# A first table of twelve full tiles, made from seven images' counts, beside the last image's router

## The edit

Two tables take the place of one. The first counts only seven images and lists twelve tiles that are full by those counts (`is_ge` with the count less 128); SyncE loads the first six of them as soon as it stands and the rows of seven images are scattered. To make it, image 6's router moves from the last causal stage into the last window stage, and the first table's steps take its place in VectorE's groups of the causal stage. The last image's router is cut into pieces that stand between the first tiles; its scatter comes behind the first pair's. The second table, over all counts less the twelve tiles taken, is made in three pieces behind the first three pairs, and SyncE waits for it and the last scatter before it loads rows of tile 12. The weight ring and the read-back buffer move behind the attention's buffers in `R`. The two results of a pair go to one PSUM bank and are copied out by one instruction.

```diff
+EARLY = 12
-        w1_ring = [R[:, j * W1:(j + 1) * W1] for j in range(WRING)]
+        w1_ring = [R[:, at + j * W1:at + (j + 1) * W1] for j in range(WRING)]
# sync
             sp.wait_ge(s("e_tiles"), 1)
             load_weights(0, 0)
-            sp.wait_ge(s("scattered"), 64 * B)
+            sp.wait_ge(s("scattered"), 64 * (B - 1))
...
-            for t in range(4):
+            for t in range(WRING):
                 rows_ahead(t, t)
+            for t in range(WRING):
+                load_weights(t + WRING, t, lambda: sp.wait_ge(s("f_y"), t + 1))
+
+            sp.wait_ge(s("e_tiles"), 2)
+            sp.wait_ge(s("scattered"), 64 * B)
+            for t in range(EARLY - WRING, WRING + 4):
+                rows_ahead(t, t % WRING)
# gpsimd
             c_root("h", B - 1)
-            c_scatter(B - 1)
...
-            with pool.Fori(0, NSORT // 2) as n:
+            f_body(0, True)
+            c_scatter(B - 1)
+            with pool.Fori(1, NSORT // 2) as n:
                 f_body(n, True)
# scalar, last window stage, and after the last causal stage
                 if i + 1 == B:
+                    squares("h", i - 1)
                     c_raw(i)
-                    squares("h", i - 1)
                     heads()
+                    router(i - 1)
                     run(steps)
...
-            squares("h", B - 1)
-            m_head(B - 1)
-            router(B - 1)
             for t in range(2):
                 f_rows(t, t)
+            squares("h", B - 1)
             for t in range(2):
                 f_silu(t, t)
             for t in range(2, 4):
                 f_rows(t, t)
+            m_head(B - 1)
+            router(B - 1)
# vector, last window stage
                 if i + 1 == B:
+                    m_rows(i - 1)
                     for t in range(2):
                         rotate(i, t)
-                    m_rows(i - 1)
+                    highest_logit(i - 1)
                     run(split)
+                    probabilities(i - 1)
+                    highest()
+                    strike()
+                    masks(i - 1)
+                    earlier(i - 1)
                     run(copies)
# vector, last causal stage
-                if i >= 1:
+                if i + 1 == B:
+                    between[0].append(lambda: weights(m))
+                    between[1].append(lambda: sorted_rows(m))
+                    for k, steps in zip(range(3, 8), first_table):
+                        between[k].append(steps)
+                elif i >= 1:
                     between[1].append(lambda: highest_logit(m))
...
+            def first_full():
+                dve.wait_ge(s("zeroed"), 16 * (B + 1))
+                elink(nc.vector.tensor_scalar(counts[:, 0, :], TOTAL, -float(P), None, ALU.add))
+                tiles_of(ALU.is_ge)
...
+            first_table = [first_full, first_sums, first_blocks, lambda: entered(0, EARLY), first_done]
...
# vector, after the last causal stage
             causal_sums(B - 1)
-            m_rows(B - 1)
-            highest_logit(B - 1)
...
             for t in range(2):
                 f_place(t, t, 0)
+            m_rows(B - 1)
             for t in range(2):
                 f_mult(t, t)
             for t in range(2, 4):
                 f_place(t, t, 0)
+            highest_logit(B - 1)
+            probabilities(B - 1)
+            highest()
+            strike()
+            masks(B - 1)
+            earlier(B - 1)
...
-                        dve.wait_ge(s("f_y"), t + r + 1)
-                        nc.vector.tensor_copy(y_f[:, r, :], (M0, M1)[r][:, 0:C]).then_inc(s("f_yc"), 1)
-            f_body(0, True, True)
+                    dve.wait_ge(s("f_y"), t + 2)
+                    nc.vector.tensor_copy(y_f[:, :, :], two(M0[:, 0:2 * C])).then_inc(s("f_yc"), 2)
+                    run(after.get(j, []))
+            f_body(0, True, True, {0: [lambda: weights(B - 1), lambda: sorted_rows(B - 1)]},
+                   {0: [rest_sums], 2: [rest_blocks], 4: [rest_done]})
# tensor, last window stage, last causal stage, and after it
                     m_head(i - 1)
+                    logits(i - 1)
                     transpose_qk(pe, CAUSAL, i, n1=3)
...
-                if i >= 1:
+                if i + 1 == B:
+                    extra[0] = lambda: ranks(i - 1)
+                elif i >= 1:
                     extra[1] = lambda: logits(i - 1)
                     extra[(10, "transposed")] = lambda: ranks(i - 1)
...
-            m_head(B - 1)
-            logits(B - 1)
-            ranks(B - 1)
-            nc.tensor.matmul(T1[:, 0:E1], cstb("ones"), before_all[:, NT, :], start=True, stop=True).then_inc(s("e_pos"), 1)
...
+            m_head(B - 1)
+            pe.wait_ge(s("c_u"), nth_square("h", B - 1))
...
+                    run(mixed.get(j, []))
                     if more or j + 2 < TURN:
                         pe.wait_ge(s("f_xTc"), t + 4)
                         f_gate_up(t + 2, j + 2, n)
...
+                    run(behind.get(j, []))
                     pe.wait_ge(s("f_yc"), t + 2)
                     f_down(t, j)
-            turns(pe, NSORT // TURN, f_body)
+            f_body(0, True, {0: [lambda: logits(B - 1)]}, {0: [lambda: ranks(B - 1)]})
+            turns(pe, NSORT // TURN, f_body, first=1)
```

More of the change, by code:

```diff
@@ L78 @@
 NCF = _lay(CF, [("ident", P), ("iota_slot", CAP), ("iota_tok", P), ("cos", 2 * HD), ("sin", 2 * HD),
-                ("tiles", 16), ("sorted", NSORT), ("half", 2), ("neg", 6), ("back", 1), ("place", NT + 2), ("experts", E1), ("spread", P), ("regions", E1), ("limit", 2)])
+                ("tiles", 16), ("sorted", NSORT), ("half", 2), ("neg", 6), ("back", 1), ("place", NT + 2), ("experts", E1), ("spread", P), ("regions", E1), ("limit", 2), ("upto", E1 * E1)])
 NCB = _lay(CB, [("identb", P), ("tri", P), ("ones", P), ("mask_n", 4 * KW0), ("mask_w", 512),
@@ L108, in constants @@
     put(f, CF, "limit", 2 * TOK + np.arange(2)[None, :] * P + p[:, None])
+    e = np.arange(E1)
+    put(f, CF, "upto", np.tile((e[None, :] <= e[:, None]).reshape(1, -1), (P, 1)))
     put(f, CF, "spread", (p[:, None] % 32 == HD) & (p[:, None] // 32 == p[None] // 32))
@@ L340, in build @@
         mT = R[:, at:at + KC * 2 * P].rearrange("p (k t) -> p k t", k=KC)[0:KP, :, :]
-        assert at + KC * 2 * P <= low[0]
+        at += KC * 2 * P
+        assert at <= low[0]
+        w1_ring = [R[:, at + j * W1:at + (j + 1) * W1] for j in range(WRING)]
+        at += WRING * W1
+        y_back = R[:, at:at + 2 * NT * C].rearrange("p (k n c) -> p k n c", k=2, n=NT)
+        assert at + 2 * NT * C <= RALL - 4 * FF
         rope_c = xs_words[:, 0:15 * HD].rearrange("p (h e) -> p h e", e=HD)
@@ L365, in build @@
         tile_n = sb("tile_n", [P, NSORT])
+        early = sb("early", [P, E1 + 2])
+        ahead_by = sb("ahead_by", [P, E1])
         h1 = R[:, RALL - 4 * FF:RALL].rearrange("p (r f) -> p r f", r=4)
-        y_back = R[:, WRING * W1:WRING * W1 + 2 * NT * C].rearrange("p (k n c) -> p k n c", k=2, n=NT)
         BK = [ctx.enter_context(nc.psum_tensor(f"bank{j}", [P, 512], F32)) for j in range(8)]
@@ L372, in build @@
         LOGITS, RANKS = M1[:, 2 * C:2 * C + 2 * E1], M1[:, 2 * C + 2 * E1:2 * C + 4 * E1]
+        TOTAL = M1[:, 2 * C + 4 * E1:2 * C + 5 * E1]
         def score_bank(a, u):
@@ L428, in build @@
                   "c_logits", "c_negmax", "c_expl", "c_pool", "c_masks", "c_rank", "c_slots", "c_done", "w_var", "w_rstd", "w_xn", "w_xT", "w_xTc", "c_raw", "m_xT", "m_xTc",
-                  "e_pos", "e_link", "e_tiles", "scattered", "zeroed", "f_place", "f_go", "e_empty", "g_link", "g_out", "stored",
+                  "e_link", "e_tiles", "scattered", "zeroed", "f_place", "f_go", "e_empty", "g_link", "g_out", "stored",
                   "back0", "back1", "back2", "back3"):
@@ L962, in rows_ahead, with f_body @@
                 load_rows(t + WRING, j, lambda: (sp.wait_ge(s("f_xT"), t + 1), sp.wait_ge(s("f_place"), t + 1)))
-            for t in range(4):
+            for t in range(WRING):
                 rows_ahead(t, t)
-            def f_body(n, more):
-                for j in range(0, TURN, 2):
+            for t in range(WRING):
[4 more added lines that the diff above has]
+                rows_ahead(t, t % WRING)
+            def f_body(n, more, j0=0):
+                for j in range(j0, TURN, 2):
                     for r in range(2):
@@ L974, in f_body @@
                             load_weights(t + WRING, (j + r) % WRING, lambda: sp.wait_ge(s("f_y"), t + 1))
-            turns(sp, NSORT // TURN, f_body)
+            f_body(0, True, WRING)
+            turns(sp, NSORT // TURN, f_body, first=1)
             for r in range(2):
@@ L1193, in c_causal @@
                     before[3] = lambda: squares("u", i + 1)
-                if i >= 1:
+                if 1 <= i < B - 1:
                     before[4] = lambda: router(i - 1)
@@ L1248, in _ @@
             nc.vector.memset(before_all[:, 0, :], 0.0)
```

(76 more changed lines are left out.)

## The computation

```python
def block2(x):                                   # 8 images of 256 tokens, 192 channels
    x = x + L1_conv(ln_c(x))                     # window attention
    t = ln_t(x)
    h = t + attention(rms_norm(t, norm1_w))      # causal, 12 heads, per image
    x2d = rms_norm(h, norm2_w).reshape(2048, 192)
    probs = softmax(x2d @ w_router)              # 16 experts
    vals, idx = top_k(probs, 2)
    combine = sum(one_hot(idx, 16) * (vals / sum(vals))[..., None])
    moe = 0
    for e in range(16):
        gate, up = split(x2d @ w_gate_up[e])     # 192 -> 2 x 384
        moe = moe + combine[:, e:e+1] * ((silu(gate) * up) @ w_down[e])
    return x + (h + moe)
```

## Baseline

| | |
|---|---|
| median of 3 runs | 1266.11 us |
| profiled execution, its own time | 1268.68 us |
| its span in the trace | 1266.9 us |
| busy: PE / DVE / ACT / POOL | 1035.6 / 738.9 / 488.2 / 321.6 us |
| granted TensorE clock, mean | 0.939 |
| in_ffn_w loads | 48, 864 KB each, 5.5 us from issue to landing (median) |
| sorted_x rows loads | 48, 129 KB each |

### Profiler output for the unedited kernel

How to read it: one execution, slowest core, us unless ns; L and a number is a source line. 1 busy time by engine, 2 the same in 40 slices (tenths; PEclk the granted TensorE clock), 3 DMA queues, 4 the chain that set the end, 5 groups by cost and what they waited for, 6 DMA issues and landing times.

```text
span 1266.9 us, 26138 instructions
## 1 busy us (share of the span) xinstructions
PE 1035.6 (82%) x9573; PEld 803.9 (63%) x9573; DVE 738.9 (58%) x2299; ACT 488.2 (39%) x1221; POOL 321.6 (25%) x516
## 2 busy tenths in 40 slices
PE   4899999999998799776787887788877745899992
PEld 3677776777776355565575666566655535888882
DVE  6586686686584144255767776768677653233334
ACT  1453453453452122042555455555456421112210
POOL 0000000000000820364636455354110121222222
PEclk8999999999998899887999999999998767999996
DMA  9052152242243999000000000000000006888885
GB/s 351 18 142 88 53 141 82 59 141 77 64 141 114 291 418 376 13 1 1 1 2 1 18 1 19 1 19 8 11 18 1 18 22 236 288 292 284 301 288 168
DMA packets 69040, 144.61 MB, mean 114 GB/s; under 512 B 4896, under 2 KB 55360, under 8 KB 66656
## 3 DMA queue, kind: packets, MB, share of 16 engines
q1 hardware_dynamic: 64352, 132.75, 31.6%
q0 software_dynamic: 4608, 10.79, 2.6%
HBM read 97.22 MB, written 46.30 MB: 113 GB/s over the span
## 4 chain that ended last, share of the span: by engine, by line
PE 37%; DVE 26%; issue 22%; ACT 6%; POOL 5%; DMA 4%; another core or an unknown queue 1%; POOLq 0%; DVEq 0%; ACTq 0%; SPq 0%
DVE neg_max L705 5%; PE bank L1769 4%; PE bank L560 3%; PE bank L605 3%; PE bank L627 3%; PE bank L799 3%; PE bank L1906 3%; PE bank L669 2%; PE bank L1797 2%; DVE R L678 2%; POOL sorted_x L1052 2%; PE bank L806 2%; DMA R<-in_ffn_gu 2%; POOL token_y L1083 2%; ACT R L734 2%
## 5 line engine op out<-in xcount | busy, mean ns | idle before, releaser
L734 ACT ACTIVATE R<-bank,neg_max 128x128 f32<-128x128 f32 (+2 forms) x576 | 189.1, 404 | 143.0 <-DVE neg_max L705 142.9
L1040 POOL TENSOR_SCALAR R<-cf,ids_rel 128x128 bf16<-128x128 f32 x256 | 169.4, 678 | 0.3
L605 PE MATMUL bank<-cf,R 128*128 128x128 f32 x864 | 136.5, 282 | 27.8 <-ACT R L743 14.4
L705 DVE TENSOR_REDUCE neg_max<-bank 128x2 f32<-128x352 f32 (+2 forms) x216 | 129.9, 609 | 33.5 <-PE bank L588 28.0
L605 PEld LDWEIGHTS bank<-cf,R 128*128 128x128 f32 x864 | 96.7, 144 | 45.6 <-ACT R L734 31.0
L992 POOL TENSOR_TENSOR rstd<-mean_var,cf 128x2 f32<-128x2 f32 x24 | 4.7, 194 | 461.5 <-DVE mean_var L862 461.5
L757 ACT ACTIVATE R<-bank 128x1024 bf16<-128x1024 bf16 x72 | 70.5, 1021 | 77.6 <-PE bank L560 77.2
L1769 PE MATMUL bank<-R 64*116 64x256 f32 (+1 forms) x512 | 97.9, 400 | 0.0
L560 PE MATMUL bank<-cb,R 128*128 128x128 bf16 x1008 | 70.7, 234 | 27.2 <-DVE R L545 27.1
L560 PEld LDWEIGHTS bank<-cb,R 128*128 128x128 bf16 x1008 | 65.3, 106 | 35.3 <-DVE R L545 26.0
L1684 DVE TENSOR_TENSOR R<-R,bank 128x384 f32<-128x384 f32 x48 | 26.6, 554 | 104.0 <-ACT R L1218 98.7
(11 more groups left out here) (250 smaller groups left out, 1942.1 us busy)
## 6 DMA issues: line engine op xcount, KB each, us to landing
R<-in_ffn_w SPq DMA_DIRECT2D x48, 864.0 KB, 5.5
sorted_x<-cmp SPq DMA_DIRECT2D x8, 4128.0 KB, 16.4
R<-in_ffn_gu SPq DMA_DIRECT2D x16, 1392.0 KB, 18.9
R<-in_ffn_dn SPq DMA_DIRECT2D x16, 768.0 KB, 16.3
xs_words<-sorted_x SPq DMA_DIRECT2D x48, 129.0 KB
R<-token_y SPq DMA_DIRECT2D x8, 384.0 KB, 6.6
rows<-R SPq DMA_DIRECT2D x8, 224.0 KB, 2.3
out_x<-x_all SPq DMA_DIRECT2D x16, 96.0 KB, 2.5
```

The costliest lines, as they stand in the source:

```text
L605: ins = nc.tensor.transpose(PT[u % 2][:, at + g * P:at + (g + 1) * P], probs[:, u % 3, g * kw + c0:g * kw + c0 + P], ident)
L705: nc.vector.tensor_reduce(neg_max[:, u % 4, 0:g], score_bank(a, u)[:, 0:g * kw].rearrange("p (g k) -> p g k", g=g), AX, ALU.max, negate=Tr ...
L734: ins = nc.scalar.activation(probs[:, u % 3, g * kw:(g + 1) * kw], score_bank(a, u)[:, g * kw:(g + 1) * kw], ACT.Exp, bias=neg_max[:, u % ...
L1040: ins = nc.gpsimd.tensor_scalar(comb_s[:, t, j, :], cst("iota_tok"), ids_rel[:, j:j + 1], None, ALU.is_equal)
```

## On the chip

The edit saved 1.3% of the run time.

The changed kernel takes 1250.7 us, the median of 4 runs (1249.4 to 1255.44), against 1266.66 us for the kernel before beside it: a ratio of 0.9874, 95% interval 0.9846 to 0.9902. It is 16 us faster.

The account below looks back on a forecast made before the run. Latency, not an engine, was taken to bound the kernel where the change acts. Terms: -23 + 4.5 + 3 + 1 - 2 = -16.5, or 1249 us; it predicted 1248 us, range 1238 to 1259.

Parts of the forecast that it names:

- Saved: 23 us forecast: From last projection to first down projection: 21 us instead of 44.4, so 23 us saved.
- I put the first down projection at 21 us after the projection: After the last image's projection: 21 us against 44.4, with router matmuls, two activation-table loads and ranks wait among first two pairs.
- Window stage: +4.5 forecast: Image 6's rows wait behind scatters, rotation follows them, router's logits and masks join: last attention delayed 4 to 5 us.
- the router's logits and masks: In the window stage: they join the rows and rotation, within the 4 to 5 us delay of the last attention.
- Last causal stage: +3 forecast: Inside the last attention VectorE gets about 7.5 us of slots and first table instead of 3 of router: another 3.
- The change leaves this loop as it is: Loop of tile pairs: unchanged, 23 further pairs taking 169.8 us to the last down projection, 7.4 a pair.
- a second table of +1: The second table of tiles costs perhaps 1 us.
- tiles loaded ahead -2: The first three pairs, loaded ahead, give back about 2 us.
- The way to slower that the prediction named: First tiles: half clock, logits and ranks waits put first down projection 40 us after projection; 1268 us; slower 0.04.

## Afterwards

### Why the prediction held, and which of its terms did not

The main cause is the one forecast: latency was taken off TensorE's path. Between the last attention's projection and the first down projection (there is one for each of the 24 pairs of tiles) TensorE used to wait for the last image's router, then for the table, then for the first weights and rows; now it takes tiles at once. That stretch fell from 44.4 to 13.1 us. Both halves of the change are needed for it. With the router put whole ahead of the tiles again, tables and early loads kept, it is 25.1 us and the kernel 11 us slower than the changed one; with the loads held back until that projection, the router left among the tiles, it is 23.2 us and the kernel 9 us slower. Either half alone leaves 5 to 7 of the 16 us.

**Saved: 23 us forecast, 31.3 measured.** The term that was mis-sized is "I put the first down projection at 21 us after the projection"; it came at 13.1. The prediction does not divide its 21 us. A start 2 us behind the projection and the 12.9 us that the first pairs took before make 15 of them, so some 6 us stood for the router's matmuls, two activation-table loads and the wait for the router's ranks (each token's place in its expert's region). None of that lengthened the path: from its first gate and up matmul to the first down projection the changed kernel took 12.2 us with the router's pieces among them. The granted clock was 1.00 in the whole stretch and the first 24 gate and up matmuls took 2.94 us against 4.54 before; the masks that the ranks need stood 0.8 us before TensorE had done the second pair's gate and up. Where a gap was left ahead of the tiles, the clock was lower: with the loads held, TensorE idled 6.9 us and the first 24 matmuls took 5.50 us at a granted clock of 0.55. The Trainium skill, "TensorE: Matmul & The Clock Gate", section "Part 1: The HAM clock gate", says that the array drops to half rate when it idles and comes back with work; these two traces agree, with the levels 1.2 and 2.4 GHz as 0.50 and 1.00 of the granted clock. The two extra activation-table loads, 1.28 us each, stood where ScalarE had nothing that TensorE waited for. The Trainium skill, "ScalarE activation tables: per-element evaluation and per-set limits", section "What a function is on this engine", gives 1283 ns for one; the trace agrees. Against the two other kernels with the old code in this stretch (46.1 and 47.8 us instead of 44.4) the saving is larger still, 33.0 and 34.7 us.

**Window stage: +4.5 forecast, +4.2 measured.** The mechanism was as described: the normalized rows of image 6, the last but one, wait behind the scatters, VectorE idles 5.1 us, and the rotation follows. (GpSimd had `rstd` ready at 994.7 us; the last 0.7 us are the wait for a scatter to land.) The rotation starts 7.0 us after the add of image 6's projection, against 2.4 before: these 4.6 us are the whole delay, and the router's logits and masks, which were to join in, add nothing that shows. That the rotation could go first, into that gap, was not tried.

**Last causal stage: +3 forecast, +1.4 measured, which understates it.** The 21.7 us of the kernel before come from a trace in which the granted clock was 0.89 in this stage and the last projection took 2.93 us. In two further kernels with the same attention, one with another tile order and one with only the weight ring moved, the stage took 19.9 us at a clock of 1.00; against these the changed kernel's 23.15 us, at 0.93, are +3.25, about what was forecast. The weight stream beside the stage's end cost some 0.7 us: with the loads held the stage took 22.5 us (one trace), in four kernels that load early 23.15.

**Loop and end: -1 forecast (a second table of +1, tiles loaded ahead -2), +8.8 measured.** This step failed in sign: "The change leaves this loop as it is" did not hold. The order of SyncE's first loads, the copy of the results, the place of the weight ring and the order of the tiles had all changed, and the first two cost; what the second table costs by itself was not measured. SyncE issues six loads of rows ahead of the weights of tile 6, and the last of these rows wait for VectorE, so the weights leave some 4 us after their slot is free; down projections 1 to 6 took 3.2 us more, and with the weights issued first they took 38.7 us, as before the change. But then the pairs behind took 1.8 us more, and the kernel's time, 1247.3 us, cannot be told from that of the changed kernel. The joined copy of a pair's results waits until both earlier scatters have landed; this costs 2.5 us behind the last down projection, where the kernel with two copies took 24.8 us to the end instead of 27.3, and by the paces of one trace each (7.83 us a pair joined, 7.72 with two copies, 7.63 before the change) about 2 us in the loop. What remains of the pace, 1.4 us over 16 pairs, is little more than the scatter of the loops with the old copies (7.63 to 7.70, or 1.1 us), and stays open. The new place of the weight ring did not cost, and the order of the tiles does not seem to: the ring alone moved in the kernel before, or its tiles alone put in an order in which still fewer neighbours share an expert, left the time unchanged (ratio 1.0, within 0.0017).

That the forecast of 1248 us was so near the 1250.7 is luck: 8.3 us too little saving and 7.9 us too little cost nearly cancelled. The direction and the mechanism of the gain were right; its size and the cost in the loop were not. The way to slower that the prediction named, TensorE at the half clock and waiting for the router's ranks so that the first down projection comes 40 us after the attention's projection, did not come about: neither the half clock nor that wait was there.

### What to carry to other kernels

A serial tail of small steps, here a router, a table and first loads, can be taken off the path if part of its answer is known early: twelve tiles that are full by seven of eight counts cannot be changed by the last. Cut every one of the waits: here the router or the loads, put back alone, moved the start by 10 to 12 us. And read a stage that a change "leaves as it is" for its joined waits and for the order in which one queue issues: a wait for both of two things, or loads that stand behind loads not yet allowed, can give time back.

### What was not expected of the hardware

- Weight loads at 279 GB/s beside the last 10 us of the attention went with a causal stage some 0.7 us longer, no more (22.5 us without them in one trace, 23.15 with them in four kernels).
- A queue's median time from issue to landing went from 5.4 to 6.5 us with only the ring's place altered and to 6.7 with only the tile order altered, at the same time of the kernel and nearly the same pace; it says nothing of the stream's rate.
- Directly behind the attention's projection the first pair of tiles ran at the full clock; behind a gap of 6.9 us its first matmuls met the half clock (5.50 us instead of 2.94), so the gap cost its length and 2.6 us more.
